# A two-half recurrent scan: decay arguments a block ahead, a small ring for the inputs, and a new order on each engine

### Which function is being tuned?

```python
dt_A = soft_clamp(dt[..., None] * A[None, None], -8.0, 8.0, 0.5)   # the decay arguments
dA = jnp.exp(dt_A)
def step(h, inp):
    dAt, dBt, xt, Ct = inp
    h = dAt * h + dBt * xt[..., None]
    h_norm = jnp.sqrt(jnp.sum(h * h, axis=(1, 2), keepdims=True))
    scale = jnp.minimum(20.0 / (h_norm + 1e-08), 1.0)
    h = h * scale
    y = jnp.einsum('bdn,bn->bd', h, Ct) + Dp * xt
    return (h, y)
...
x = _layernorm(x + _L0_attn_ref(x, ...), axis=-1)
```

### What was edited?

The decay arguments of a whole block are made in the block before, into a ring of two blocks. They are made per state n, with all 16 sequences and 16 steps in one operation (a tensor times a per-partition scalar), from a staged copy of `dt`. In a block, steps 0 to 7 make one such operation on each of two engines, steps 8 to 11 two, and steps 12 to 15 none. The inputs v go through a ring of 16 steps, loaded in halves of 8. `C` is spread in two halves of a block. The LayerNorm operations on VectorE move from the end of a step to a place between the two halves. The order changes on VectorE (clamp of half 0 ahead of the state of half 1), on ScalarE (tanh and exp both between the two squares) and on TensorE (the output product of the same step behind the input product).

```diff
+Z_STEPS = 12
+        ring = sb("ring", [P, 2, TB, DH, CH, CB * N])
+        z_of = [ring[:, i].rearrange("p t h c (b n) -> p h n (c b) t", n=N) for i in range(2)]
+        def z_at(s):
+            one = 2 * Z_STEPS - N
+            if s < one:
+                return (s,)
+            return (2 * s - one, 2 * s - one + 1) if s < Z_STEPS else ()
...
 # GpSimd
+            def low_decay_arguments(par, n):
+                g.tensor_scalar(z_of[par][:, 0, n], dt_blk[:, 0], a_exp[:, 0, n:n + 1], 1.0,
+                                ALU.mult, ALU.mult).then_inc(z_low, 1)
...
+                    inverse_norm(T, par, s, 0)
+                    for n in z_at(s):
+                        low_decay_arguments(1 - par, n)
...
-            for T in range(AHEAD):
...
-                for c in range(CH):
-                    half_of_decay_arguments(T, T, c)
+            g.wait_ge(dt_staged, 1)
+            for n in range(N):
+                low_decay_arguments(0, n)
...
 # ScalarE
-                    decay_tanh(T + LEAD, (s + LEAD) % TB)
+                    decay_tanh(T + LEAD, par if ahead < TB else 1 - par, ahead % TB)
+                    decay_exp(T + LEAD - 1, par if ahead - 1 < TB else 1 - par, (ahead - 1) % TB)
                     square(T, s, 1)
-                    decay_exp(T + LEAD, (s + LEAD) % TB)
...
 # TensorE
                     for c in range(CH):
-                        if s:
-                            output_product(T - 1, k, s - 1, c)
-                        elif not first:
-                            output_product(T - 1, k - 1, TB - 1, c)
                         pe.wait_ge(h_done[c], T + 1)
                         input_product(T + 1, s + 1, c)
+                        output_product(T, k, s, c)
                         norm_product(T, c)
...
 # VectorE
+            def stage_dt(k):
+                if not (isinstance(k, int) and k == 0):
+                    dve.wait_ge(z_low, N * k)
+                    dve.wait_ge(z_high, N * k)
+                for hf in range(DH):
+                    ins = dve.tensor_copy(dt_blk[:, hf], block_dt(k, hf))
+                ins.then_inc(dt_staged, 1)
...
+            stage_dt(0)
+            dve.wait_ge(dt_staged, 1)
+            for n in range(N):
+                high_decay_arguments(0, n)
+            stage_dt(1)
             dve.wait_ge(b_loaded, 16 * len(V_PIECES))
             for b in range(B - ACT_WIDENS):
                 wide, b_all, own = widening(b, 0)
...
-                    state(T, s, 0)
+                    state(T, par, s, 0)
+                    for n in z_at(s):
+                        high_decay_arguments(1 - par, n)
                     if s or not first:
                         clamp_norm(T - 1, 1)
-                    half_of_decay_arguments(T + AHEAD, (s + AHEAD) % TB)
                     decay(T, s, 0)
-                    state(T, s, 1)
+                    # widening (first block) or one LayerNorm operation
+                    if s == 13:
+                        stage_dt(k + 2)
                     clamp_norm(T, 0)
+                    state(T, par, s, 1)
                     decay(T, s, 1)
-                    # widening (first block) or one LayerNorm operation
```

More of the change, by code:

```diff
@@ L22 @@
 BLOCKS = L // TB
-AHEAD = 8
+HB = TB // 2
 LEAD = 4
 ACT_WIDENS = 2
-EARLY = 4
+Z_STEPS = 12
 EPS = 1e-5
@@ L90, in state_space @@
         b_pc = b_wide[1][:, 4 * bn:7 * bn].rearrange("p (q n) -> p q n", q=3)
[L91 to L94, removed]
+        ring = sb("ring", [P, 2, TB, DH, CH, CB * N])
+        slot_1 = ring[:, 1].rearrange("p t h c n -> p (t h c n)")
+        dt_rows = slot_1[:, 0:TILES * D]
+        v_work = slot_1[:, TILES * D:2 * TILES * D]
+        z_of = [ring[:, i].rearrange("p t h c (b n) -> p h n (c b) t", n=N) for i in range(2)]
         rows = [x_cols[:, i * D:(i + 1) * D] for i in range(DH * TOK // D)]
@@ L104, in state_space @@
         clamped = [sb(f"clamped{c}", [P, 1]) for c in range(CH)]
-        scale = [sb(f"scale{c}", [P, TB]) for c in range(CH)]
+        scale = [sb(f"scale{c}", [P, 2, TB]) for c in range(CH)]
         own_scale = [sb(f"own_scale{c}", [P, TB, CB]) for c in range(CH)]
@@ L147, in state_space @@
         v_stored = sem("v_stored")
-        v_early, v_loaded = sem("v_early"), sem("v_loaded")
+        v_loaded = [sem(f"v_loaded{i}") for i in range(2)]
         a_ready = sem("a_ready")
@@ L153, in state_space @@
         pool_chain = sem("pool_chain")
+        dt_staged = sem("dt_staged")
         z_low = sem("z_low")
@@ L183, in half, with block_dt, slot_v @@
             return t[:, i * HT * D:(i + 1) * HT * D]
+        def z_at(s):
[3 more added lines that the diff above has]
+            return (2 * s - one, 2 * s - one + 1) if s < Z_STEPS else ()
+        def block_dt(k, hf):
+            return dt_cols[:, hf, bass.ds(k * TB, TOK)].rearrange("p (b t) -> p b t", t=L)[:, :, 0:TB]
+        def slot_v(s):
+            return v_rows[:, s % TB * D:(s % TB + 1) * D]
         def widening(b, part):
@@ L230, in _, with load_v @@
                     for c in range(CH):
-                        sp.dma_start(c_col[:, c, :], c_scratch.rearrange("n (b t) -> b n t", b=B)
+                        sp.dma_start(c_col[:, c, 0:L], c_scratch.rearrange("n (b t) -> b n t", b=B)
                                      [c * CB:(c + 1) * CB]).then_inc(c_loaded, 16)
             sp.wait_ge(v_stored, 96)
-            def load_v(start, size, at, done=v_loaded):
+            def load_v(start, i):
                 for q, count in enumerate(V_PIECES):
-                    sp.dma_start(v_rows[3 * q * B:(3 * q + count) * B, bass.ds(at * D, size * D)],
+                    sp.dma_start(v_rows[3 * q * B:(3 * q + count) * B, i * HB * D:(i + 1) * HB * D],
                                  v_scratch[0:count].rearrange("q (b t) d -> (q b) (t d)", b=B)
-                                 [:, bass.ds(start * D, size * D)]).then_inc(done, 16)
-            load_v(0, EARLY, 0, v_early)
-            load_v(EARLY, TB - EARLY, EARLY)
+                                 [:, bass.ds(start * D, HB * D)]).then_inc(v_loaded[i], 16)
+            for i in range(2):
+                load_v(i * HB, i)
             for c in range(CH):
@@ L261, in store_x1_rows, with load_next_v @@
                         .then_inc(x1_stored[c], 16)
-            def load_next_v(k):
-                sp.wait_ge(v_loaded, 16 * len(V_PIECES) * (k + 1))
-                load_v((k + 1) * TB, TB, (k + 1) * TB)
+            def load_next_v(k, i):
+                for c in range(CH):
+                    sp.wait_ge(input_done[c], k * TB + (i + 1) * HB)
+                load_v((k + 1) * TB + i * HB, i)
             load_x_rows(0)
-            load_next_v(0)
+            load_next_v(0, 0)
+            load_next_v(0, 1)
             with nc.sync.Fori(1, BLOCKS - 1) as k:
                 load_x_rows(k)
-                load_next_v(k)
+                load_next_v(k, 0)
                 store_x1_rows(k - 1)
+                load_next_v(k, 1)
             load_x_rows(BLOCKS - 1)
-            sp.wait_ge(v_loaded, 16 * len(V_PIECES) * BLOCKS)
-            load_v(0, 1, L)
+            for c in range(CH):
+                sp.wait_ge(input_done[c], (BLOCKS - 1) * TB + HB)
+            load_v(0, 0)
             store_x1_rows(BLOCKS - 2)
@@ L295, in _ @@
             g.wait_ge(pool_chain, 3)
[L297 to L304, removed]
@@ L327, in block_steps, with spread_scales, spread_c @@
-            def block_steps(k, first):
+            def spread_scales(k, par, c):
+                g.wait_ge(scale_done[c], k * TB + 1)
+                g.tensor_tensor(own_scale[c][:, :, :], scale[c][:, par, :].unsqueeze(2).broadcast_to([P, TB, CB]),
+                                own_batch.unsqueeze(1).broadcast_to([P, TB, CB]), ALU.mult)\
+                    .then_inc(scale_spread[c], 1)
+            def spread_c(k, i, c):
+                g.tensor_tensor(turned_diagonal[c][:, i * HB:(i + 1) * HB],
+                                c_col[:, c, bass.ds(k * TB + i * HB, HB)].unsqueeze(2).broadcast_to([P, HB, CB]),
+                                own_batch.unsqueeze(1).broadcast_to([P, HB, CB]), ALU.mult).then_inc(c_spread[c], 1)
@@ new lines, in skip_rows, with inverse_deviation @@
+            def skip_rows(k, c, i):
+                part = slice(i * P, (i + 1) * P)
+                if i == 0:
+                    g.wait_ge(xblk_in[c], 16 * (k + 1))
+                    g.wait_ge(x_skip_free[c], k + 1)
+                ins = g.tensor_tensor(x_skip[c][:, part], x_blk[c][:, part], dp1[:, part], ALU.mult)
+                if i:
+                    ins.then_inc(xskip_done[c], 1)
+            def inverse_deviation(k, c):
+                g.wait_ge(var_done[c], k)
+                g.tensor_tensor(rstd[c][:, :], var_eps[c][:, :], minus_half[:, :], ALU.pow).then_inc(rstd_done[c], 1)
@@ L328, in block_steps @@
+            def block_steps(k, par, first):
                 for s in range(TB):
@@ L331, in block_steps @@
```

(191 more changed lines are left out.)

53 lines of the change are left out of this document (16 added, 37 removed).

### Where does the old version spend its time?

One profiled execution on the slowest core, in us unless ns is written; L12 is line 12 of the kernel. 1 busy time (PEld: TensorE's weight loads), 2 busy tenths in 40 slices (PEclk: granted clock), 3 DMA queues, 4 the chain that ended last, 5 costly groups with the idle time before them and its releaser, 6 DMA issues. The chain is left out here.

```text
span 721.0 us, 12854 instructions
## 1 busy us (share of the span) xinstructions
PE 604.0 (84%) x3498; PEld 460.4 (64%) x3498; DVE 489.9 (68%) x1589; ACT 376.2 (52%) x1077; POOL 341.8 (47%) x646
## 2 busy tenths in 40 slices
PE   3834889999999999999936699999999999999740
PEld 2433556666666666666523589898989898988640
DVE  1799998888898888989833464646464646463446
ACT  0586777787777877787722124242424242424123
POOL 0027878888888888888820222222222222222115
PEclk9955999999999999999976799999999999999975
DMA  7157020030300203010029504030303030400003
GB/s 247 10 148 176 21 53 2 1 88 0 87 0 23 65 0 87 0 33 0 15 81 263 176 27 110 27 111 25 111 25 111 25 111 25 111 13 25 9 18 102
DMA packets 42524, 46.16 MB, mean 64 GB/s; under 512 B 8472, under 2 KB 40200, under 8 KB 41368
## 3 DMA queue, kind: packets, MB, share of 16 engines
q1 hardware_dynamic: 42504, 45.93, 23.4%
HBM read 35.54 MB, written 6.71 MB: 59 GB/s over the span
## 5 line engine op out<-in xcount | busy, mean ns | idle before, releaser
L309 POOL TENSOR_TENSOR scale<-clamped,minus_half 128x1 f32<-128x1 f32 x224 | 139.2, 622 | 53.7 <-DVE clamped L704 52.8
L1016 POOL TENSOR_TENSOR ln_rstd<-ln_var,minus_half_b 112x1 f32<-112x1 f32 x64 | 41.1, 649 | 236.8 <-DVE ln_var L1400 236.8
L545 PE MATMUL y_ps<-x_cols,turned_c 128*128 128x256 f32 x448 | 136.4, 387 | 0.5 <-POOL turned_c L324 0.2
L690 DVE SCALAR_TENSOR_TENSOR x_cols<-decayed,scale,input_ps 128x256 f32<-128x256 f32 x224 | 107.4, 480 | 34.0 <-POOL scale L309 21.4
L448 ACT ACTIVATE x_cols<-x_cols 128x256 f32<-128x256 f32 x224 | 93.3, 416 | 67.8 <-DVE x_cols L690 67.5
L536 PEld LDWEIGHTS norm_ps<-sumsq,const 128*128 128x128 f32 x448 | 67.5, 190 | 81.7 <-ACT x_cols L448 81.1
L301 POOL TENSOR_TENSOR ring<-dt_cols,a_exp 128x128 f32<-128x128 f32 x240 | 103.1, 433 | 5.2 <-ACT dt_cols L424 5.2
L536 PE MATMUL norm_ps<-sumsq,const 128*128 128x1 f32 x448 | 85.8, 261 | 20.5 <-ACT x_cols L448 9.1
L524 PE MATMUL decay_ps<-const,ring 128*128 128x128 f32 x452 | 96.1, 295 | 0.0
L698 DVE TENSOR_TENSOR decayed<-x_cols,decay_ps 128x256 f32<-128x256 f32 x224 | 93.1, 416 | 0.1
L530 PE MATMUL input_ps<-v_rows,b_wide 128*128 (+1 forms) x226 | 62.4, 276 | 11.6 <-DVE b_wide L679 11.6
(11 more groups left out here) (149 smaller groups left out, 976.1 us busy)
## 6 DMA issues: line engine op xcount, KB each, us to landing
ctx_cols<-in_ctxT SPq DMA_DIRECT2D x16, 375.0 KB
ctx_rows<-in_ctx SPq DMA_DIRECT2D x16, 375.0 KB
v_rows<-v_pieces SPq DMA_DIRECT2D x12, 384.0 KB, 5.1
all_rows<-fresh SPq DMA_DIRECT2D x16, 224.0 KB, 4.7
w<-in_L_xattn_w SPq DMA_DIRECT2D x2, 1024.0 KB, 11.7
gate_w<-in_gateT SPq DMA_DIRECT2D x1, 2048.0 KB, 18.3
x_cols<-in_xT SPq DMA_DIRECT2D x2, 896.0 KB, 8.7
turned_c<-in_x SPq DMA_DIRECT2D x1, 1792.0 KB, 14.2
```

Of the source, the lines that this page charges most:

```text
L309: g.tensor_tensor(scale[c][:, s:s + 1], clamped[c][:, :], minus_half[:, :], ALU.pow)\
L545: pe.matmul(y_ps[c][:, 0:D], turned_set[c][:, s * P:(s + 1) * P], h[c][s % 2], start=(s == 0), stop=(s == TB - 1)).then_inc(y_step[c], 1)
L690: dve.scalar_tensor_tensor(out=h[c][s % 2], in0=decayed[c][:, :], scalar=scale[c][:, (s - 1) % TB:(s - 1) % TB + 1], in1=input_ps[c][:, 0: ...
```

### How fast was the old version?

| what | value |
|---|---|
| time, median of 3 runs | 722.92 us (722.75 to 723.06) |
| span of the profiled execution | 721.0 us |
| TensorE matmul busy | 604.0 us (84%) |
| VectorE busy | 489.9 us (68%) |
| ScalarE busy | 376.2 us (52%) |
| GpSimd busy | 341.8 us (47%) |

### Did it help?

New time over old: 1.0285, so slower.

The changed kernel takes 744.21 us (median of 5 runs, 740.37 to 745.30) where the kernel before takes 722.86 us in the same series (722.01 to 723.06). The ratio is 1.0285, with a 95% interval from 1.0262 to 1.0308: it is slower by about 21 us. The profiled execution is the fastest of the five, so its span of 738.6 us is 17.6 us, not 21, above that of before.

A forecast was written before the change was run, and what follows sets the result against it. The prediction took the VectorE ring tying the two half-batches together as the bound, with no engine full. It summed 723 + 11 ahead of the scan - 2 inside it to 732 us, range 717 to 750.

The forecast's parts named there:

- a ring of state, clamp and power through both halves: On VectorE in the scan, each half's clamp stands behind the other's state: 1.33 us per half step, some 2.6 a step.
- an ordinary step in about 2.5 us: In the scan after the change, half 1 goes through state, argument, clamp, power, state, decay: about 2.5 us.
- steps 8 to 11 take about 3.0 us, bound by GpSimd: In each block, GpSimd's two arguments (1.7 us) and two powers of 0.6 us make these steps about 3.0 us.
- the scan gains 0 to 5 us, taken as 2: Over the scan of 112 steps, the new order saves perhaps 0 to 5 us in all; the sum subtracts 2.
- The blocks themselves came out as forecast, about 42 us: In the scan, a block was to take about 42 us, against some 42 before, with 2.5 in the other twelve steps.
- the scan starts 11 us later: Ahead of the scan, VectorE's staging and widenings wait for GpSimd's sixteen arguments (13.7 us): 13.7 + about 1 - 4 = 11.

### Why was the forecast right in direction and too small?

The main cause of the loss is the jump back of a loop whose body had grown from one block to two. With only the blocks written out, the changed kernel fell from 744.2 to 731.5 us; with only the body doubled, the kernel before rose from 722.9 to 737.4 us. At each of the two jumps VectorE stood for over 3 us (3.03 and 3.08) though all its inputs were ready, while one packet of instructions was moved in; in the kernel before, none is moved at four of its jumps back. TensorE, idle for that time, then ran at half clock (granted 0.50) for about 10 us behind the first jump and 7 behind the second. The second cause is VectorE's doubled decay arguments in steps 8 to 11: with one of the two moved out of the way, the kernel took 737.0 us. With both put right the kernel took 725.2 us. The rest is a scan that starts 6.9 us later, which the faster ordinary steps nearly pay for.

The forecast was 732 us, from 723 + 11 ahead of the scan - 2 inside it. Point by point:

- That the old order was bound by a ring of state, clamp and power through both halves, and that the new order breaks it and runs an ordinary step in about 2.5 us: right. The steps measured 2.50 us, on the path that was named (state, argument, clamp, power, state, decay).
- That steps 8 to 11 take about 3.0 us, bound by GpSimd: right in size, mostly 3.05 to 3.18, by luck, since the reason is wrong. The forecast summed GpSimd's two arguments and two powers. In the trace GpSimd is idle for 0.67 us in such a step, waiting for a clamp that stands behind VectorE's two arguments (1.22 us). With only VectorE's second argument moved behind that clamp the kernel took 737.0 us instead of 744.2 and the steps 2.84 to 2.98 us. What stays above 2.50 is VectorE's one argument, 0.80 us while GpSimd makes two and 0.51 in an ordinary step.
- That the scan gains 0 to 5 us, taken as 2: this is the step that failed. From its first to its last state the scan grew by 14 us, from 295.9 to 310.0 us. The blocks themselves came out as forecast, about 42 us; written out they take 42.35 to 42.67 against 42.45 before. But the forecast took the same length for every block and gave no price to the jump, though the change turned the loops from six rounds of one block into three of two. The term was left out, and it measured 12.7 us.
- That TensorE would run at half clock behind each jump was not seen either; its price is part of the 12.7 us. The output matmul now stands between a state and its norm matmul; at half clock it takes 1.06 to 1.22 us, the clamp waits for it, and a step takes up to 3.9 to 4.1 us. The first three steps behind the two jumps took 11.30 and 9.86 us; where no jump precedes them in the same kernel they take 7.56. The old order is not spared: with its loop body doubled, these three steps took 8.91 and 10.58 us, against 8.39.
- That the scan starts 11 us later: right in mechanism, too large. GpSimd's sixteen arguments took 11.41 us, 0.713 each, not 13.7; the widenings behind them took 5.23 us, not 6.87 (before, they ran beside GpSimd's arguments, now behind them). The start moved by 6.9 us. This term was 4 us too large, and so hid a part of the missing one.

With 6.9 for 11 and 12.7 for the jump in the forecast's sum, it gives 723 + 7 + 13 - 2 = 741 us, near the 744.2 measured. Of what remains, the steps themselves are a part: by the profiled executions the doubled ones cost 12.5 us and the others gave back 9.5, a loss of 3 in place of the gain of 2.

### What carries over to other kernels?

When a change turns a loop's body into a longer one, as a ring with two slots easily does, put a price on the jump back and look at the first operation behind it in the trace: idle time put down to issue, on an engine whose inputs are ready, is a sign of that price, and the DMA view shows whether instructions were moved in meanwhile. Look at TensorE's granted clock behind such a standstill too: here some 3 us of idling were followed by 7 to 10 us at half clock, and with a long matmul between a state and its norm matmul the steps there were up to 1.5 us longer. When an operation is doubled in a step, ask which operation stands behind it on the same engine; the engine with the larger sum of work need not be the one that sets the step.

### What did the runs show of the hardware that was not expected?

- A jump back over one block cost nothing that can be seen, over two blocks 3.03 to 6.54 us of issue in VectorE (3.03 and 3.08 in the changed kernel, 5.36 and 6.54 in the kernel before with its body doubled), with one packet of instructions moved in each time. Why the doubled old body pays more was not found. In the changed kernel ScalarE's first operation behind the first jump waits for VectorE's; what each other engine's jump would cost by itself was not separated.
- The same VectorE operation (128x256 f32 times a scalar per partition) took 0.49 us with GpSimd on its powers, 0.80 with GpSimd on its own arguments, and 0.69 on average in a row of sixteen beside GpSimd's sixteen (11.11 us). GpSimd's took 0.71 us in an ordinary step and 0.713 in that row. The Trainium skill ("SBUF — State Buffer", SBUF: two separate sides) says that the two engines share one pair of ports, which, against some kinds of VectorE operation, one of them holds for a whole instruction. The trace agrees in that VectorE's operation is longer beside GpSimd's, 0.80 against 0.49; whether one blocks the other for a whole instruction is not shown, and sixteen of each ran side by side in 11.11 and 11.41 us.
